# Cross-attention and mixture of experts: where TensorE's q projection and input transposes stand in a unit of attention

## The edit

TensorE's `prologue_rest` and `ffn_transposes` move from the end of a unit to right behind its raw scores, ahead of `minus_max`. In units 3 to 7 the output projection moves from ahead of `minus_max` to behind it. The expert transposes come in the third and fourth unit of four, instead of the second and third, and ScalarE's `copy_x2` follows them. Of the matmuls that only keep TensorE going, units 0 to 2 keep 4 instead of 18.

```diff
@@ scalar, four_units
                     if k in (1, 2) and not (first or second):
                         add_norm(n - 2, k - 1)
-                        if third and k == 1:
-                            act.wait_ge(low_ready[4], 4)
-                        copy_x2(2 * n - 5 + k)
+                    if third and k == 2:
+                        act.wait_ge(low_ready[4], 4)
+                    if k > 1 and not (first or second):
+                        copy_x2(2 * n - 6 + k)
@@ tensor, four_units
                     raw_scores(u, k, 2 * n + k // 2, first and k == 0)
-                    if first and k < 3:
-                        keep_going(6)
-                    if first and k == 3:
-                        pe.wait_ge(wo_loaded, 16 * 4 * NGRP)
-                    if not (first and k < 3):
-                        project_out(u - 3, (k - 3) % 4, first and k == 3)
+                    if u < PAIRS:
+                        prologue_rest(u)
+                    if first and k == 0:
+                        keep_going(4)
+                    if n == 2 and k == 2:
+                        pe.wait_ge(qlo_ready, PAIRS)
+                    if k > 1 and inputs:
+                        ffn_transposes(2 * n - 6 + k, n > 2 or k > 2)
+                    if u >= PAIRS:
+                        project_out(u - 3, (k - 3) % 4, False)
                     values = not (first and k < 2)
...
                     minus_max(u, k)
+                    if first and k == 3:
+                        pe.wait_ge(wo_loaded, 16 * 4 * NGRP)
+                    if 3 <= u < PAIRS:
+                        project_out(u - 3, (k - 3) % 4, u == 3)
                     if values:
                         for half in range(2):
                             weighted_values(u - 2, (k - 2) % 4, half)
-                    if u < 2 * 4:
-                        prologue_rest(u)
-                    if n == 2 and k == 1:
-                        pe.wait_ge(qlo_ready, PAIRS)
-                    if k in (1, 2) and inputs:
-                        ffn_transposes(2 * n - 5 + k, n > 2 or k > 1)
```

## The program it belongs to

```python
# x: (16, 256, 128), ctx: (16, 64, 128), 16 heads of 8, all float32
q = (layernorm(x) @ Wq.T).reshape(16, 256, 16, 8).transpose(0, 2, 1, 3)
k, v = the same of ctx with Wk, Wv
scores = einsum('bhqd,bhkd->bhqk', q, k) / sqrt(8)
attn = softmax(scores, axis=1)               # over the 16 heads
x = x + (attn @ v, heads joined) @ Wo.T
y = layernorm(x)
# top 2 of 8 routed experts by sigmoid(y @ centroids.T + bias), 2 shared experts, 128 -> 512 -> 128 with gelu
x = x + y + shared_out(y) + routed_out(y)
```

## Where the time went without the edit

| | |
|---|---|
| median of 3 runs | 427.21 us (427.15 to 431.2) |
| profiled execution | 429.58 us, its span 427.8 us |
| mean granted TensorE clock | 0.913 |
| busy: TensorE matmul | 321.8 us (75%) |
| busy: VectorE | 312.4 us (73%) |
| busy: ScalarE | 282.3 us (66%) |
| busy: GpSimd | 269.3 us (63%) |
| units 0 to 15 | maximum of unit 0 starts at 28.16 us, of unit 15 at 140.57 us |

### One profiled run, no edit

The page is one execution under the profiler, slowest core; times in us unless marked ns, Lnnn a source line. Parts: engine busy times, 40 slices in busy tenths (PEclk is TensorE's granted clock), DMA queues, the critical chain, the costliest instruction groups (busy, mean ns, idle before and its releaser), DMA issues.

```text
span 427.8 us, 12009 instructions
## 1 busy us (share of the span) xinstructions
PE 321.8 (75%) x4112; PEld 249.3 (58%) x4113; DVE 312.4 (73%) x628; ACT 282.3 (66%) x530; POOL 269.3 (63%) x274
## 2 busy tenths in 40 slices
PE   5777656566677476879985999789999999999400
PEld 1565334444454363656653766569898998999300
DVE  4779777997999958984869674646666676766257
ACT  3869776778587645558864588547676676767165
POOL 6435757789787890377677772507777777777700
PEclk9989999979989957789999799969999999999855
DMA  8963223330000000011111540131332323231087
GB/s 265 304 189 160 75 74 100 91 91 20 2 2 2 2 2 0 20 52 51 40 49 54 136 66 14 39 100 51 94 90 76 92 71 80 78 96 54 10 325 264
DMA packets 28892, 36.17 MB, mean 85 GB/s; under 512 B 4900, under 2 KB 23975, under 8 KB 28336
## 3 DMA queue, kind: packets, MB, share of 16 engines
q1 hardware_dynamic: 24304, 27.13, 20.9%
q0 software_dynamic: 4544, 8.44, 6.3%
HBM read 21.74 MB, written 14.72 MB: 85 GB/s over the span
## 4 chain that ended last, share of the span: by engine, by line
PE 37%; DVE 23%; issue 16%; POOL 13%; DMA 5%; ACT 3%; SPq 1%; POOLq 1%; DVEq 0%; ACTq 0%
DVE Z L880 5%; POOL results L505 5%; POOL E L425 4%; PE banks L1501 3%; PE banks L1516 3%; PE banks L1515 3%; PE banks L1502 3%; PE banks L1503 3%; DVE E L954 3%; PE banks L1517 3%; PE banks L1433 3%; PE banks L1435 2%; PE banks L1437 2%; DVE Mx L875 2%; PE banks L1418 2%
## 5 line engine op out<-in xcount | busy, mean ns | idle before, releaser
L505 POOL DMA_INDIRECT results<-E,qRep x78 | 86.1, 1104 | 44.4 <-issue 26.5
L495 POOL DMA_INDIRECT gathered<-xs,slot x64 | 65.9, 1030 | 46.6 <-issue 18.6
L1171 DVE TENSOR_TENSOR E<-hid,E 128x512 f16<-128x512 f32 x78 | 54.0, 693 | 38.0 <-ACT E L747 37.0
L425 POOL TENSOR_TENSOR E<-E,rZ 128x1024 f32<-128x1024 f32 x32 | 68.3, 2156 | 21.0 <-DVE rZ L883 21.0
L745 ACT ACTIVATE hid<-banks 128x512 f32<-128x512 f32 x78 | 46.8, 600 | 43.9 <-PE banks L1503 24.7
L954 DVE TENSOR_TENSOR E<-hid,E 128x512 f16<-128x512 f32 x64 | 46.5, 738 | 18.8 <-ACT E L708 18.2
L707 ACT ACTIVATE hid<-banks 128x512 f32<-128x512 f32 x64 | 38.7, 605 | 31.2 <-PE banks L1419 30.3
L1433 PE MATMUL banks<-wprojL,E 128*128 128x128 f16 x256 | 48.7, 226 | 13.5 <-DVE E L954 13.4
L1515 PE MATMUL banks<-wprojL,E 128*128 x312 | 56.3, 219 | 1.6 <-issue 0.9
L1517 PE MATMUL banks<-wprojH,E 128*128 x312 | 55.8, 219 | 0.0
L1516 PE MATMUL banks<-wprojH,E 128*128 x312 | 55.8, 219 | 0.0
(11 more groups left out here) (206 smaller groups left out, 829.9 us busy)
## 6 DMA issues: line engine op xcount, KB each, us to landing
qRep<-gathered SPq DMA_DIRECT2D x39, 129.0 KB, 2.3
qRep<-q_rows SPq DMA_DIRECT2D x32, 128.0 KB, 2.5
qRep<-results SPq DMA_DIRECT2D x8, 512.0 KB, 7.5
X<-in_x SPq DMA_DIRECT2D x4, 512.0 KB, 6.8
q_rows<-qRep SPq DMA_DIRECT2D x8, 256.0 KB, 2.1
out<-X SPq DMA_DIRECT2D x8, 256.0 KB, 4.2
xs<-in_wproj_t SPq DMA_DIRECT2D x1, 1536.0 KB, 6.6
results<-E,qRep POOLq DMA_INDIRECT x78, 2.8
```

The source lines that it names most:

```text
L425: g.tensor_tensor(heads, heads, rZ[:, k % 2, :].unsqueeze(1).unsqueeze(3).broadcast_to([P, HH // 2, P, 2]), ALU.mult).then_inc(attn_ready, 1)
L495: g.indirect_dma_start(out=gathered, out_offset=bass.IndirectOffsetOnAxis(ap=slot[:, k, i:i + 1], axis=0), in_=xs[:, i, :], in_offset=None ...
L505: g.indirect_dma_start(out=results, out_offset=bass.IndirectOffsetOnAxis(ap=xg[:, k, h, 2 * D:ROW].bitcast(I32), axis=0), in_=yg[:, k, h, ...
```

## Expected

In the first eight units VectorE's list was taken to set the pace. The terms 12.5 + 2 + 7 - 2 gave about 20 us more: 447 us forecast, 438 to 454 at 8 in 10.

## Timing with the edit

Slower: a run takes 4.8% more time than it did.

The changed kernel takes 448.6 us (median of 10 runs, 448.08 to 450.86), the kernel before 428.3 us (10 runs beside them): a ratio of 1.0476, 95% interval 1.0448 to 1.0505. The profiled execution took 448.94 us, its span is 447.2 us.

The account below looks back on a forecast made before the run.

Parts of the forecast that it names:

- The wait moved onto the path: Units 2 to 6: subtraction waits behind maximum, sum, low half of q and projection, starting 5.33 us later; 12.5 us lost.
- The output projection's part of it: Output projection now stands between subtraction and next raw scores: about 0.5 us on each of four units, 2 us.
- The clock: Units 2 to 6: TensorE idles over 5 us, so projection, transposes and subtraction run slower; 1.4 us a unit, 7 us.
- What comes back later: Unit 9: expert transposes waiting 2.74 us for GpSimd no longer hold the next raw scores; 2 us back.
- The strongest case against it: VectorE finishes low half of q early, projection fits under the maximum, only later gain remains: about 425 us; no separate chance.

## Afterwards

### Why the prediction was right

The kernel became 20.3 us slower, 448.6 against 428.3 us; 447 us had been forecast, with 438 to 454 as the range. The main cause is the q projection ahead of the subtraction of the maximum, where TensorE waits for VectorE (6.24 us in each of units 3 to 6) before it can subtract: with the projection and the input transposes alone put back behind the weighted values the kernel took 428.44 us, 0.9992 of the time before (0.9961 to 1.0023).

- **The wait moved onto the path (forecast 12.5 us, and 2 us for the output projection).** The forecast said that TensorE, in program order, would wait for VectorE's low half of q, behind maximum and sum, before it could subtract, so that exponentials and sum no longer run side by side. That is what the trace shows: in unit 4 the subtraction starts 8.98 us after the maximum, not 2.43. With the clock kept up it starts 7.67 us after it (unit 3), 5.24 us later than before, where 5.33 had been forecast. The path behind it differs a little: the forecast ran it through the exponentials to the next raw scores, but in the changed kernel the exponentials are done 0.67 us before these start (unit 4), and what holds them is TensorE's own list of subtraction, output projection and weighted values. The size of the loss: with TensorE kept busy through the wait by matmuls that nobody reads, so that the clock stays up, units 2 to 6 took 55.71 us against 41.87 before, 13.8 us more, where 14.5 had been forecast for both terms. That the wait is for VectorE's sum is shown from the other side: with the low half of q moved ahead of the sum and the clock kept up, the kernel took 424.61 us, 15.1 us less than with the clock kept up alone.
- **The output projection's part of it** was put at 2 us. With it alone put back ahead of the subtraction, the kernel took 446.9 us instead of 448.6, with overlapping intervals (units 3 to 6 were 0.32 to 1.30 us shorter): a size of that order, not measured more closely.
- **The clock (forecast 7 us) was the mis-sized term.** It had been put at 1.4 us a unit, from one output projection that took 2.04 instead of 1.16 us after a gap of 2.85 us; by that row the moved work would lose 2 us a unit, and the forecast took 1.4 of them. In each of the units 3 to 5, TensorE idled 6.24 us, and the 4.73 us behind the wait of unit 4 were granted 0.50 of the clock. The same work at 1.00 took 2.53 us, so it is 2.2 us a unit, the whole of it. Kept up, it brought the kernel from 448.6 to 439.66 us: 9.4 us by the ratios, 10.9 us by units 2 to 6 of the profiles (66.61 less 55.71).

The Trainium skill, "TensorE: Matmul & The Clock Gate", section "HAM oscillation — how this bites in real kernels", tells of the same pattern: a wait between two bursts of matmuls lets the clock fall, and every burst pays for it anew. Its rule, half of the throttled time, would make 4.73 us cost 2.4 us, an estimate; the trace has 2.2 us.

- **What comes back later (forecast 2 us) was right as a sum and not in its parts.** Units 7 to 14 took 2.08 us less. The forecast was that unit 9 gets shorter, since the next raw scores no longer stand behind the expert transposes, which waited 2.74 us for GpSimd. Unit 9 gave 1.48 us. Unit 11 took 1.17 us more: the transposes that moved there wait for ScalarE's copy, ahead of the subtraction, and the clock falls there too (0.50 from 136.01 to 138.63 us). Timeline of the changed kernel, unit 11:

```profile
136.01 1.01 PE L1375 MATMUL banks<-ident,xs 128*128 128x128 f16 x8 [2.50 <-ACT x L661]
136.81 2.02 PE L1326 MATMUL banks<-wo,oT 128*128 128x128 f32 x8
138.63 1.14 PE L1304 MATMUL banks<-Mx,negI 128*128 128x512 bf16 x4
```

  The maximum had been done at 136.86, so the subtraction came 1.77 us late. Unit 7 gave 1.57 us that nobody had forecast (below).
- **The total came closer than its terms, which is in part luck.** Between the two profiled executions, wait and output projection cost 13.8 us (14.5 forecast) and the clock 10.9 (7), and units 7 to 14 gave 2.1 back (2). Another 1.0 us ahead of unit 2 and 2.3 us behind the last unit stand in no term of the forecast; about half of the first lies ahead of anything that was changed, and the second is less than that part differs among kernels that are alike there (284.33 to 287.79 us). Together that is 19.4 us, and the 3.9 us missing for the clock were nearly made up for by gains that nobody had forecast.
- **The strongest case against it**, that VectorE would have the low half of q ready early enough, and the kernel would take about 425 us, is what VectorE's other order and a kept clock gave, 424.61 us. It needs both: with VectorE's order alone the kernel took 432.66 us, since the wait of about 3 us that stays still lowers the clock (0.59 in unit 4).

From kernel to kernel, the wait behind the sum is worth 15.1 us with the clock kept up (439.66 against 424.61), and the clock 9.4 us in the kernel that waits. With both gone the kernel is 3.9 us faster than the one before (424.61 against 428.48); whether the change gives that or VectorE's other order is open, since that order was not tried on the kernel before. The three add up to the whole by the way they are taken, and each holds only for the order in which it was measured.

### What to carry to other kernels

Before work is moved into an engine's gap, ask what it waits for: behind an in-order engine's wait, everything that follows waits too, and here TensorE's gap was a wait for VectorE's maximum, while the moved projection needed a result that VectorE had only 3.7 us after that (in unit 4, 72.46 against 68.73 us). Look for the order on the other engine that goes with the move; here one VectorE operation placed ahead of its sum took back 16 of the 20 us. And the gap that grew on TensorE was paid twice, as time and as the clock of what came behind it; fill such a gap with no more matmuls than fit, counted from the trace.

### What the runs showed of the hardware that was not expected

Small VectorE operations of eight elements per partition took 0.78 and 1.10 us in unit 7 of the kernel before, while GpSimd subtracted weights (L410):

```profile
84.98 2.28 POOL L410 TENSOR_TENSOR wprojL<-xs,wprojH 128x512 f16<-128x512 f32 x2
...
85.38 0.78 DVE L865 TENSOR_SCALAR var<-mv 128x8 f32<-128x8 f32 x1
...
86.20 1.10 DVE L868 TENSOR_SCALAR half_var<-var 128x8 f32<-128x8 f32 x1
```

In the changed kernel GpSimd has nothing to do at that point, and the same operations took 0.16 and 0.17 us:

```profile
109.09 0.16 DVE L866 TENSOR_SCALAR var<-mv 128x8 f32<-128x8 f32 x1
...
109.28 0.17 DVE L869 TENSOR_SCALAR half_var<-var 128x8 f32<-128x8 f32 x1
```

The difference, 1.55 us, is about what unit 7 gave back (1.57). With the low half of q early and 12 matmuls in the wait, GpSimd's two subtractions came beside these operations again: the operations took 0.94 and 1.09 us, and unit 7 took 8.36 us, not 6.65. That is not all that moves this unit: with 26 matmuls in the wait the operations took 0.16 and 0.17 us, and the unit took 7.44. In the kernel before, the second operation ended at 87.30 us, GpSimd's second subtraction at 87.26. The Trainium skill, "SBUF — State Buffer", section "Who interferes with whom", says that such VectorE operations can take a pair of ports that GpSimd shares, and that the later one is blocked until the first is through; the trace agrees with it, but no run here took the two apart.

The clock fell behind waits of very different lengths. In the kernel before, TensorE's waits of 1.34 to 1.73 us in units 3 to 6 left it at 1.00. With the projection put back, a wait of 2.4 to 2.5 us for the maximum stands in each of units 3 to 6, and their clock was 0.82, 1.00, 0.81 and 0.80. With VectorE's order alone changed, a wait of 3.11 us came in each of units 3 to 6, which were granted 0.82 to 0.83 as a whole, and the work behind the wait of unit 4 0.59.
